# A gated recurrence whose candidate product goes from 32-bit operands to scaled 16-bit parts

## The chip, the cores and the metric

The program runs on one core of one Trainium2 chip. The metric is device time in microseconds (us) of that core; three runs of the kernel before gave a median of 473.18 us (472.92 to 473.23). TensorE is called PE below (its weight loads PEld), VectorE DVE, ScalarE ACT, GpSimd POOL, and the queue that issues the DMAs SP.

## What is computed

Input x has 64 sequences of 64 steps with 256 features; there is a condition vector of 256 features per sequence. First a gated recurrent layer runs over the 64 steps, with h the state (64 sequences x 256):

```
z  = sigmoid(x_t W_z + h U_z + vz)
r  = sigmoid(x_t W_r + h U_r + vr)
hh = tanh(x_t W + (r * h) U + vh)
h  = (1 - z) * h + z * hh
```

vz, vr and vh are the condition's products with C_z, C_r and C plus biases. Causal attention over each sequence's 64 states follows and is added to x. Then every token is scaled by a softmax weight taken over the sequences, and a mixture of 8 experts (the best 2 by a router, each a 256 x 256 layer) is added. Everything is in float32, so the kernel splits operands into a high and a low part where it multiplies in a cheaper type.

## The kernel before

The features lie on the 128 partitions, in KC = 2 halves (k for the half of the contraction, m for the half of the output); the 64 sequences are the columns. So a product inside the recurrence is 128x128 weights against 128x64 columns. The recurrence runs in rounds of eight steps, with two sets of three PSUM banks (parity 0 and 1) of four steps each: while the four steps of one set run, the input products x_t W of the next four steps are issued into the other set, as 36 matmuls of 256 columns (`input_terms`), nine in each step. They are called fills here; `issue(pieces, n)` issues the next n of them.

One step t of `scan_eight` on PE issues, in this order: 16 products of the 16-bit high part of h with both parts of U_r and U_z, 8 products of the low part of h (the reset gate's four first), three 16-bit products of 256 columns for the attention's projections (`issue_qvk`), FILL_FRONT = 1 fill, the candidate products, and the other eight fills. In the last four steps no fills are left, and `keep_busy` issues four matmuls on zeros instead. The candidate products are four, one for each k and m, of float32 `u_cand` with float32 `rh`; the trace shows each as two records.

The other engines of a step: ACT takes the two halves of the reset gate out of PSUM (L588, sigmoid, with the scale as a column operand `rz_scale`), the update gate (L592), and the two halves of the candidate (L595, tanh, no scale). DVE forms `rh` (reset times state) by halves (L901), `kept` (L905), and then from each half of the candidate `zc` (L909), the 16-bit `h_high` (L914), the float32 state `h` (L917) and the 16-bit `h_low` (L835). DVE issues them in the order zc 0, h_high 0, zc 1, h 0, h_high 1, h 1, h_low 0, h_low 1. The `kept` step and the jobs for other stages (splits of input and weights, ranges) lie between these. The engines are tied by counting semaphores, and each engine works through its list in the order in which it is written.

Before the first step the weights are prepared. SP loads the first two thirds of U (U_r and U_z) as one transfer of 512 KB into `u_raw`; a maximum over it on DVE (L772), a spread over the partitions by PE (L1239) and some small DVE steps give one power of two, `rz_scale`. ACT makes the high parts (`w_hi`, `u_rz[:, 0]`), DVE the low ones (`w_lo`, `u_rz[:, 1]`). The candidate's third of W is split without the scale; its third of U is loaded by itself, as float32 `u_cand`. Behind the last of these (L829) DVE takes the range of the attention's weights (L838), PE spreads it (L1404), issues twelve input products of the reset gate (L1370) and begins the first step that has a recurrent product (L1274).

Of the kernel before, what the change touches and what calls it, by code (L numbers as in the profile page):

```python
# [51 lines left out]
FILL_FRONT = 1  # L52
# [4 lines left out]
def adaln_attn_ffn_kernel(nc, xT_in, x_in, condT_in, w_in, u_in, c_in, gate_bias_in, wqvk_in, wo_in,  # L57
                          weT_in, be_in, wrT_in, br_in, out):
    ctx = ExitStack()
    with ctx:  # L60
# [47 lines left out]
        u_rz = sb("u_rz", [P, 2, KC, 2 * D], F16, early)  # L108
# [14 lines left out]
        u_cand = sb("u_cand", [P, KC, D], F32, scan)  # L123
# [9 lines left out]
        rh = sb("rh", [P, KC, B], F32, scan)  # L133
        kept = sb("kept", [P, KC, B], F32, scan)
# [40 lines left out]
        u_raw = rows[:, 2 * KC * GATES * D:2 * KC * (GATES + 1) * D].rearrange("p (n c) -> p n c", n=KC)  # L175
# [8 lines left out]
        s_u = sem("s_u")  # L184
# [67 lines left out]
        s_rh = sem("s_rh")  # L252
        s_zc = sem("s_zc")
# [110 lines left out]
        def _(sp):  # L364
# [8 lines left out]
            sp.dma_start(u_raw, u_v[:, :, 0:H_GATE * D]).then_inc(s_urz_raw, 16)  # L373
# [5 lines left out]
            sp.dma_start(u_cand[:], u_v[:, :, H_GATE * D:GATES * D]).then_inc(s_u, 16)  # L379
# [55 lines left out]
            sp.wait_ge(s_z, T)  # L435
# [81 lines left out]
        def _(act):  # L517
# [18 lines left out]
            for k in range(KC):  # L536
                act.wait_ge(s_w[k], 16)
                act.copy(w_hi[:, k, h_cols], w_raw[:, k, h_cols]).then_inc(s_whi, 1)
                if k == 0:
                    act.wait_ge(s_rz_scale, 1)  # L540
                act.activation(w_hi[:, k, z_cols], w_raw[:, k, z_cols], ACT.Copy,
# [11 lines left out]
            for m in range(KC):  # L553
                act.wait_ge(s_cgate, m + 1)
                act.activation(cand[:, m, :], gate_steps(H_GATE, 0, m)[:, 0], ACT.Tanh).then_inc(s_cand, 1)
# [27 lines left out]
            def scan_step(i, s):  # L583
# [168 lines left out]
        def _(dve):  # L752
# [21 lines left out]
            def bits(column):  # L774
# [23 lines left out]
            dve.tensor_scalar(gate_bias_row[:, 0:H_GATE * KC], gate_bias_row[:, 0:H_GATE * KC], rz_scale[:, 0:1], None,  # L798
                              ALU.mult).then_inc(s_vterm, 1)
# [3 lines left out]
            dve.tensor_tensor(v_rows[:, H_GATE * KC:], projected[:, H_GATE * KC:],  # L803
                              gate_bias_row[:, H_GATE * KC:].unsqueeze(2).to_broadcast([P, KC, B]),
                              ALU.add).then_inc(s_vterm, 1)
            dve.wait_ge(s_vterm, 1)
            dve.scalar_tensor_tensor(v_rows[:, 0:H_GATE * KC], projected[:, 0:H_GATE * KC], rz_scale[:, 0:1],
# [10 lines left out]
            for k in range(KC):  # L818
                dve.wait_ge(s_whi, k + 1)
                dve.tensor_tensor(w_lo[:, k, h_cols], w_raw[:, k, h_cols], w_hi[:, k, h_cols].bitcast(F32),  # L820
                                  ALU.subtract).then_inc(s_wsplit, 1)
# [75 lines left out]
            def scan_step(i, s):  # L897
                t = i * (2 * GS) + s
                for k in range(KC):
                    dve.wait_ge(s_r, t * KC + (k + 1) - KC)  # L900
                    dve.scalar_tensor_tensor(rh[:, k, :], reset[:, k, :], 1.0 / STATE_SCALE, state(s)[:, k, :],  # L901
                                             ALU.mult, ALU.mult).then_inc(s_rh, 1)
# [16 lines left out]
                weighed(0)  # L919
                high(0)  # L920
                weighed(1)
# [297 lines left out]
        def _(pe):  # L1219
# [47 lines left out]
            def candidate_product(parity, sl, m, k):  # L1267

                return pe.matmul(gate_steps(H_GATE, parity, m)[:, sl], u_cand[:, k, m * P:(m + 1) * P], rh[:, k, :],  # L1269
                                 start=False, stop=(k == KC - 1), skip_group_check=True)  # L1270
# [22 lines left out]
            def scan_eight(i, last_round, first=0):  # L1293
                for s in range(first, 2 * GS):
# [384 lines left out]
```

## Time and profile before

| | |
|---|---|
| median of three runs | 473.18 us |
| the profiled execution | 473.37 us |
| its span, first to last instruction | 471.6 us |
| PE busy, share of span | 449.8 us, 95% |
| PEld busy | 328.9 us, 70% |
| DVE busy | 341.9 us, 73% |
| ACT busy | 185.8 us, 39% |
| granted TensorE clock | 1.000 |

The recurrence lies between about 18 us and 236 us, the attention to about 300 us, the experts behind it to the end. A busy PE is not a PE at its peak: matmuls are pipelined, and the profile models their ends. An instruction's record on DVE or ACT is longer than the distance to the next one on the same engine, as neighbours overlap.

### The profile page before, as it was taken

Reading aid. Unit: us, or ns where it says so; the run is one execution under the profiler, and the core shown is the slowest. Engines: PE = TensorE matmul, PEld = TensorE weight load, DVE = VectorE, ACT = ScalarE, POOL = GpSimd, SP = SyncE. Lnnn points to the kernel's source line nnn. Section 1 sums busy time; section 2 is a strip of 40 time slices with the busy share of each in tenths; the row PEclk is TensorE's granted clock in tenths of the full one; section 3 lists DMA queues with packets and bytes.
Section 4 is the critical chain, followed back from the end, with each engine's and each line's share of the span. In section 5 each row is a group of like instructions: output and inputs, shape, how many; then the busy total and the mean of one; then the engine's idle time right before and its main releaser. Section 6 shows DMA issues by size and latency. Waiting matters only on the chain.

```text
span 471.6 us, 12261 instructions
## 1 busy us (share of the span) xinstructions
PE 449.8 (95%) x4225; PEld 328.9 (70%) x4228; DVE 341.9 (73%) x1237; ACT 185.8 (39%) x582; POOL 11.7 (2%) x40
## 2 busy tenths in 40 slices
PE   8899999999999999999988999899999999999996
PEld 4789898988989898998668887444444444444442
DVE  3877777777777777777757776499977776677766
ACT  2645556565656556564466775311000000100000
POOL 4000000000000000000000000020000000000000
PEclk9999999999999999999999999999999999999999
DMA  7391001000100100000020000001100000000000
GB/s 266 87 288 50 26 24 44 16 29 22 44 22 22 44 22 22 0 24 12 16 76 1 2 2 1 0 1 45 35 33 22 22 22 22 33 22 22 22 26 31
DMA packets 18232, 17.98 MB, mean 38 GB/s; under 512 B 2328, under 2 KB 17440, under 8 KB 18208
## 3 DMA queue, kind: packets, MB, share of 16 engines
q1 hardware_dynamic: 18208, 17.66, 11.7%
q8 instruction: 15, 0.25, 0.2%
q14 instruction: 9, 0.07, 0.0%
HBM read 13.33 MB, written 4.19 MB: 37 GB/s over the span
## 4 chain that ended last, share of the span: by engine, by line
PE 76%; DVE 12%; ACT 7%; issue 2%; DMA 1%; SPq 0%; DVEq 0%; POOL 0%; ACTq 0%; POOLq 0%
PE bank L1551 33%; PE bank L1269 14%; PE bank L1265 12%; PE bank L1274 8%; ACT reset L588 3%; DVE rh L901 3%; ACT probs L648 2%; DVE x1l L1003 2%; PE bank L1475 1%; DMA rows<-in_u 1%; PE bank L1290 1%; PE bank L1445 1%; PE bank L1564 1%; PE bank L1223 1%; DVE row_max L993 1%
## 5 line engine op out<-in xcount | busy, mean ns | idle before, releaser
L1551 PE MATMUL bank<-we_hi,x1h 128*128 128x512 f16 x256 | 97.4, 380 | 0.7 <-DVE acc_b L1170 0.4
L1551 PE MATMUL bank<-we_hi,x1l 128*128 128x512 f16 x256 | 97.0, 379 | 0.0
L1551 PE MATMUL bank<-we_lo,x1h 128*128 128x512 f16 x256 | 97.0, 379 | 0.0
L1170 DVE SCALAR_TENSOR_TENSOR acc_b<-bank,coef,acc_b 128x256 f32<-128x256 f32 x120 | 56.9, 478 | 27.0 <-ACT acc_b L676 26.9
L1269 PE MATMUL bank<-rh,u_cand 128*128 128x64 f32 x504 | 69.4, 281 | 6.1 <-DVE rh L901 3.3
L1269 PEld LDWEIGHTS bank<-rh,u_cand 128*128 128x128 f32 x504 | 61.0, 191 | 17.4 <-DVE rh L901 17.0
L909 DVE SCALAR_TENSOR_TENSOR zc<-cand,update 128x64 f32<-128x64 f32 x126 | 28.0, 222 | 46.0 <-ACT cand L595 46.0
L676 ACT COPY acc_b<-bank 128x256 f32<-128x256 f32 x32 | 11.7, 373 | 116.5 <-PE bank L1564 116.5
L1265 PE MATMUL bank<-seq_lo,w_hi 128*128 (+1 forms) x180 | 55.6, 309 | 0.0
L1265 PE MATMUL bank<-seq_hi,w_hi 128*128 (+1 forms) x180 | 55.6, 309 | 0.0
L588 ACT ACTIVATE reset<-bank,rz_scale 128x64 f32<-128x64 f32 x126 | 32.6, 310 | 48.1 <-PE bank L1274 48.1
L1265 PE MATMUL bank<-seq_hi,w_lo 128*128 (+1 forms) x180 | 50.5, 281 | 0.0
L595 ACT ACTIVATE cand<-bank 128x64 f32<-128x64 f32 x126 | 28.1, 223 | 50.3 <-PE bank L1269 50.3
L1551 PEld LDWEIGHTS bank<-we_hi,x1h 128*128 (+1 forms) x256 | 25.0, 98 | 30.9 <-DVE acc_b L1170 0.9
L1551 PEld LDWEIGHTS bank<-we_hi,x1l 128*128 (+1 forms) x256 | 25.0, 98 | 30.2
L1157 DVE SCALAR_TENSOR_TENSOR acc_a<-bank,coef,acc_a 128x256 f32<-128x256 f32 x90 | 42.9, 478 | 3.7 <-PE bank L1551 2.6
L1551 PEld LDWEIGHTS bank<-we_lo,x1h 128*128 (+1 forms) x256 | 25.1, 98 | 25.2
L1274 PE MATMUL bank<-h_high,u_rz 128*128 128x64 f16 x1008 | 40.6, 194 | 0.0
L1274 PEld LDWEIGHTS bank<-h_high,u_rz 128*128 128x128 f16 x1008 | 33.3, 98 | 3.5 <-DVE h_high L914 0.7
L1265 PEld LDWEIGHTS bank<-seq_hi,w_hi 128*128 128x128 f32 x180 | 34.0, 189 | 0.6
L1265 PEld LDWEIGHTS bank<-seq_hi,w_lo 128*128 128x128 f32 x180 | 34.3, 191 | 0.0
L1265 PEld LDWEIGHTS bank<-seq_lo,w_hi 128*128 128x128 f32 x180 | 34.3, 190 | 0.0
(215 smaller groups left out, 719.0 us busy)
## 6 DMA issues: line engine op xcount, KB each, us to landing
stage<-in_xT SPq DMA_DIRECT2D x16, 256.0 KB, 2.6
rows<-in_x SPq DMA_DIRECT2D x4, 1024.0 KB, 7.1
out<-acc_a SPq DMA_DIRECT2D x32, 128.0 KB, 1.7
we_stage<-in_weT SPq DMA_DIRECT2D x8, 256.0 KB, 2.9
rows<-in_c SPq DMA_DIRECT2D x1, 768.0 KB, 5.1
rows<-in_w SPq DMA_DIRECT2D x2, 384.0 KB, 6.7
rows<-in_u SPq DMA_DIRECT2D x1, 512.0 KB, 5.4
u_cand<-in_u SPq DMA_DIRECT2D x1, 256.0 KB, 7.2
```

What stands on the lines that cost most here:

```text
L588: act.activation(reset[:, m, :], gate_steps(R_GATE, parity, m)[:, sl], ACT.Sigmoid, scale=rz_scale[:, 1:2]).then_inc(s_r, 1)
L595: act.activation(cand[:, m, :], gate_steps(H_GATE, parity, m)[:, sl], ACT.Tanh).then_inc(s_cand, 1)
L648: last = act.activation(probs[:, g % 2, j], score_bank(g)[:, j * P:(j + 1) * P], ACT.Exp, bias=row_bias[:, tile], scale=float(HD) ** -0.5, ...
L676: act.copy(acc_b[:, p if place is None else place], bank[:, at:at + D]).then_inc(s_biased, 1)
L901: dve.scalar_tensor_tensor(rh[:, k, :], reset[:, k, :], 1.0 / STATE_SCALE, state(s)[:, k, :], ALU.mult, ALU.mult).then_inc(s_rh, 1)
L909: dve.scalar_tensor_tensor(zc[:, k, :], cand[:, k, :], STATE_SCALE, update[:, k, :], ALU.mult, ALU.mult).then_inc(s_zc, 1)
L1157: dve.scalar_tensor_tensor(even_sum, pair[:, 0:D], coef[:, bass.ds(j * E + 2 * q, 1)], rows[:, bass.ds(j * D, D)] if q == 0 else even_sum, ...
L1170: dve.scalar_tensor_tensor(odd_sum, pair[:, D:2 * D], coef[:, bass.ds(j * E + 2 * q + 1, 1)], odd_sum, ALU.mult, ALU.add).then_inc(s_pair_ ...
L1265: pe.matmul(dst, lhsT, rhs, start=False, stop=False, skip_group_check=True)
L1269: return pe.matmul(gate_steps(H_GATE, parity, m)[:, sl], u_cand[:, k, m * P:(m + 1) * P], rh[:, k, :], start=False, stop=(k == KC - 1), sk ...
L1274: return pe.matmul(gate_steps(gate, parity, m)[:, sl], u_rz[:, part, k, gate * D + m * P:gate * D + (m + 1) * P], state_part[:, k, sl_old] ...
L1551: last = pe.matmul(bank[:], x[:, bass.ds(j * D + k * P, P)], w[:, k, cols], start=(n == 0), stop=(n == KC * SPLITS - 1))
```

## The change

The candidate's third of U joins the other two: U is loaded as one transfer of 768 KB, one maximum over all of it gives one scale for the three gates, and `u_rz` holds a high and a low 16-bit part of all three. The candidate's W, its bias and its condition term get the scale too, and the candidate's tanh takes it off again, with `scale=rz_scale[:, 1:2]`. DVE forms reset times state twice by halves, once into 16 bits (`rh_high`) and once into float32 (`rh`), without the factor 1/64, and then their difference `rh_low` in 16 bits. PE multiplies `rh_high` with both parts of U and `rh_low` with the high part: 12 products of 16 bits for four of float32. Of a step's nine fills two stand ahead of the candidate products, two between those of `rh_high` and those of `rh_low`, five behind. On DVE the second `zc` moves ahead of the first `h_high`. The last load of rows waits for the last candidate in place of the last update gate.

```diff
-FILL_FRONT = 1
+FILL_FRONT = 2
+FILL_BETWEEN = 2
-        u_rz = sb("u_rz", [P, 2, KC, 2 * D], F16, early)
+        u_rz = sb("u_rz", [P, 2, KC, GATES * D], F16, early)
-        u_cand = sb("u_cand", [P, KC, D], F32, scan)
+        rh_high = sb("rh_high", [P, KC, B], F16, scan)
+        rh_low = sb("rh_low", [P, KC, B], F16, scan)
...
-            sp.dma_start(u_raw, u_v[:, :, 0:H_GATE * D]).then_inc(s_urz_raw, 16)
+            sp.dma_start(u_raw, u_v).then_inc(s_urz_raw, 16)
...
-            sp.dma_start(u_cand[:], u_v[:, :, H_GATE * D:GATES * D]).then_inc(s_u, 16)
...
-            sp.wait_ge(s_z, T)
+            sp.wait_ge(s_cand, T * KC)
             load_rows(3)
...
-                act.copy(w_hi[:, k, h_cols], w_raw[:, k, h_cols]).then_inc(s_whi, 1)
                 if k == 0:
                     act.wait_ge(s_rz_scale, 1)
+                act.activation(w_hi[:, k, h_cols], w_raw[:, k, h_cols], ACT.Copy,
+                               scale=rz_scale[:, 0:1]).then_inc(s_whi, 1)
...
-                    act.activation(cand[:, m, :], gate_steps(H_GATE, parity, m)[:, sl], ACT.Tanh).then_inc(s_cand, 1)
+                    act.activation(cand[:, m, :], gate_steps(H_GATE, parity, m)[:, sl], ACT.Tanh,
+                                   scale=rz_scale[:, 1:2]).then_inc(s_cand, 1)
...
             dve.wait_ge(s_vterm, 1)
+            dve.scalar_tensor_tensor(v_rows[:, H_GATE * KC:], projected[:, H_GATE * KC:], rz_scale[:, 0:1],
+                                     gate_bias_row[:, H_GATE * KC:].unsqueeze(2).to_broadcast([P, KC, B]),
+                                     ALU.mult, ALU.add).then_inc(s_vterm, 1)
...
-                    dve.scalar_tensor_tensor(rh[:, k, :], reset[:, k, :], 1.0 / STATE_SCALE, state(s)[:, k, :],
-                                             ALU.mult, ALU.mult).then_inc(s_rh, 1)
+                    dve.tensor_tensor(rh_high[:, k, :], reset[:, k, :], state(s)[:, k, :],
+                                      ALU.mult).then_inc(s_rh_high, 1)
+                    dve.tensor_tensor(rh[:, k, :], reset[:, k, :], state(s)[:, k, :], ALU.mult).then_inc(s_rh, 1)
+                for k in range(KC):
+                    dve.wait_ge(s_rh, t * KC + (k + 1) - KC)
+                    dve.tensor_tensor(rh_low[:, k, :], rh[:, k, :], rh_high[:, k, :],
+                                      ALU.subtract).then_inc(s_rh_low, 1)
...
                 weighed(0)
+                weighed(1)
                 high(0)
-                weighed(1)
                 full(0)
...
                     issue(pieces, FILL_FRONT)
                     for k in range(KC):
-                        pe.wait_ge(s_rh, t * KC + (k + 1) - KC)
+                        pe.wait_ge(s_rh_high, t * KC + (k + 1) - KC)
                         for m in range(KC):
                             if k == 0 and m == 1:
                                 pe.wait_ge(s_r, t * KC)
-                            last = candidate_product(parity, sl, m, k)
-                            if k == KC - 1:
-                                last.then_inc(s_cgate, 1)
-                    issue(pieces, FILL - FILL_FRONT + (SPLITS if first and parity == 0 else 0))
+                            for part in range(2):
+                                candidate_product(parity, sl, m, k, part, rh_high)
+                    issue(pieces, FILL_BETWEEN)
+                    for m in range(KC):
+                        for k in range(KC):
+                            if m == 0:
+                                pe.wait_ge(s_rh_low, t * KC + (k + 1) - KC)
+                            last = candidate_product(parity, sl, m, k, 0, rh_low)
+                        last.then_inc(s_cgate, 1)
+                    issue(pieces, FILL - FILL_FRONT - FILL_BETWEEN + (SPLITS if first and parity == 0 else 0))
```

## Rows read from the trace of the kernel before

**Rows 1.** Page, the chain that ended last, by engine.

```profile
PE 76%; DVE 12%; ACT 7%; issue 2%; DMA 1%; SPq 0%; DVEq 0%; POOL 0%; ACTq 0%; POOLq 0%
```

**Rows 2.** Timeline of one step: start us, us, engine, line, operation [idle before].

```profile
143.47 0.52 ACT L588 ACTIVATE reset<-bank,rz_scale 128x64 f32<-128x64 f32 x2 [0.31 <-PE bank L1274]
...
143.81 0.43 DVE L901 SCALAR_TENSOR_TENSOR rh<-reset,h 128x64 f32<-128x64 f32 x2
...
144.09 0.97 PEld L1269 LDWEIGHTS bank<-rh,u_cand 128*128 128x128 f32 x8 [0.27 <-DVE rh L901]
...
144.98 0.19 PEld L1265 LDWEIGHTS bank<-seq_lo,w_hi 128*128 128x128 f32 x1
...
145.01 0.45 ACT L595 ACTIVATE cand<-bank 128x64 f32<-128x64 f32 x2 [0.77 <-PE bank L1269]
...
145.27 0.23 DVE L909 SCALAR_TENSOR_TENSOR zc<-cand,update 128x64 f32<-128x64 f32 x1 [0.70 <-ACT cand L595]
...
145.53 0.22 DVE L914 TENSOR_TENSOR h_high<-zc,kept 128x64 f16<-128x64 f32 x1
...
145.67 0.22 DVE L909 SCALAR_TENSOR_TENSOR zc<-cand,update 128x64 f32<-128x64 f32 x1
...
145.81 0.19 PEld L1265 LDWEIGHTS bank<-seq_hi,w_lo 128*128 128x128 f32 x1
...
146.04 0.52 PEld L1274 LDWEIGHTS bank<-h_high,u_rz 128*128 128x128 f16 x16
...
146.21 0.36 DVE L835 TENSOR_TENSOR h_low<-h,h_high 128x64 f16<-128x64 f32 x2
...
146.49 0.36 PEld L1274 LDWEIGHTS bank<-h_low,u_rz 128*128 128x128 f16 x8
...
146.87 0.52 ACT L588 ACTIVATE reset<-bank,rz_scale 128x64 f32<-128x64 f32 x2 [0.34 <-PE bank L1274]
```

**Rows 3.** Timeline of one of the last four steps, in which no fills are left.

```profile
226.11 0.52 ACT L588 ACTIVATE reset<-bank,rz_scale 128x64 f32<-128x64 f32 x2 [0.83 <-PE bank L1274]
...
227.68 1.03 PE L1223 MATMUL bank<-zeros 128*128 128x512 bf16 x4
...
229.51 0.52 ACT L588 ACTIVATE reset<-bank,rz_scale 128x64 f32<-128x64 f32 x2 [1.41 <-PE bank L1274]
```

**Rows 4.** Timeline of PEld at the first step: 16-bit loads, then a fill's.

```profile
18.87 0.30 PEld L1274 LDWEIGHTS bank<-h_low,u_rz 128*128 128x128 f16 x8
...
19.10 0.19 PEld L1265 LDWEIGHTS bank<-seq_hi,w_hi 128*128 128x128 f32 x1
```

**Rows 5.** Groups by line: busy us, mean ns of one | idle before, releaser.

```profile
L588 ACT ACTIVATE reset<-bank,rz_scale 128x64 f32<-128x64 f32 x126 | 32.6, 310 | 48.1 <-PE bank L1274 48.1
...
L595 ACT ACTIVATE cand<-bank 128x64 f32<-128x64 f32 x126 | 28.1, 223 | 50.3 <-PE bank L1269 50.3
```

**Rows 6.** Single lines of ACT: duration ns min/median/max, first and last start us.

```profile
L541 ACT ACTIVATE w_hi<-rows,rz_scale x2: 507/507/507, 10.5 to 12.4; 128x256 fp32r<-128x256 f32 x2
...
L538 ACT CAST w_hi<-rows x2: 400/402/404, 9.7 to 12.1; 128x256 fp32r<-128x256 f32 x2
```

**Rows 7.** Timeline of the preparation, up to the first recurrent product.

```profile
7.73 1.22 DVE L772 TENSOR_REDUCE rz_range<-rows 128x1 f32<-128x1024 f32 x1 [6.47 <-DMA rows<-in_u]
8.75 0.62 ACT L532 CAST seq_hi<-stage 128x512 fp32r<-128x512 f32 x1 [6.41 <-DMA stage<-in_xT]
...
13.39 1.13 ACT L549 ACTIVATE u_rz<-rows,rz_scale 128x1024 f16<-128x1024 f32 x1
...
14.79 1.28 DVE L829 SCALAR_TENSOR_TENSOR u_rz<-rows,rz_scale,u_rz 128x1024 f16<-128x1024 f32 x1
...
15.98 0.55 DVE L838 TENSOR_REDUCE wq_range<-wqvk 128x1 f32<-128x384 f32 x1
...
18.41 0.52 PEld L1274 LDWEIGHTS bank<-h_high,u_rz 128*128 128x128 f16 x16
```

**Rows 8.** Windows: busy us (count) of PE, PEld, DVE, ACT, POOL, granted clock, DMA.

```profile
15.00:20.00 5.00, 3.54 (x46) 3.12 (x44) 3.98 (x13) 2.46 (x9) 0.00 (x0) 1.00 0.08 19
```

More of the change, by code:

```diff
@@ L174, in adaln_attn_ffn_kernel @@
         w_raw, c_raw = raw[:, 0:KC], raw[:, KC:2 * KC]
-        u_raw = rows[:, 2 * KC * GATES * D:2 * KC * (GATES + 1) * D].rearrange("p (n c) -> p n c", n=KC)
+        u_raw = rows[:, 2 * KC * GATES * D:3 * KC * GATES * D].rearrange("p (n c) -> p n c", n=KC)
         banks = [ctx.enter_context(nc.psum_tensor(f"bank{n}", [P, 512], F32)) for n in range(8)]
@@ L183, in adaln_attn_ffn_kernel @@
         s_w = [sem(f"s_w{k}") for k in range(KC)]
-        s_u = sem("s_u")
         s_stage = [sem("s_stage0"), sem("s_stage1")]
@@ L252, in adaln_attn_ffn_kernel @@
         s_rh = sem("s_rh")
+        s_rh_high = sem("s_rh_high")
+        s_rh_low = sem("s_rh_low")
         s_zc = sem("s_zc")
@@ L554, in _ @@
                 act.wait_ge(s_cgate, m + 1)
-                act.activation(cand[:, m, :], gate_steps(H_GATE, 0, m)[:, 0], ACT.Tanh).then_inc(s_cand, 1)
+                act.activation(cand[:, m, :], gate_steps(H_GATE, 0, m)[:, 0], ACT.Tanh,
+                               scale=rz_scale[:, 1:2]).then_inc(s_cand, 1)
             act.wait_ge(s_zgate, 1)
@@ L594, in scan_step @@
                     act.wait_ge(s_cgate, t * KC + (m + 1))
-                    act.activation(cand[:, m, :], gate_steps(H_GATE, parity, m)[:, sl], ACT.Tanh).then_inc(s_cand, 1)
+                    act.activation(cand[:, m, :], gate_steps(H_GATE, parity, m)[:, sl], ACT.Tanh,
+                                   scale=rz_scale[:, 1:2]).then_inc(s_cand, 1)
             def scan_eight(i, last_round=False):
@@ L797, in _ @@
             gate_bias_row = gate_bias[:].rearrange("p g m -> p (g m)")
-            dve.tensor_scalar(gate_bias_row[:, 0:H_GATE * KC], gate_bias_row[:, 0:H_GATE * KC], rz_scale[:, 0:1], None,
-                              ALU.mult).then_inc(s_vterm, 1)
+            dve.tensor_scalar(gate_bias_row, gate_bias_row, rz_scale[:, 0:1], None, ALU.mult).then_inc(s_vterm, 1)
             dve.wait_ge(s_vproj, 1)
@@ L819, in _ @@
                 dve.wait_ge(s_whi, k + 1)
-                dve.tensor_tensor(w_lo[:, k, h_cols], w_raw[:, k, h_cols], w_hi[:, k, h_cols].bitcast(F32),
-                                  ALU.subtract).then_inc(s_wsplit, 1)
+                dve.scalar_tensor_tensor(w_lo[:, k, h_cols], w_raw[:, k, h_cols], rz_scale[:, 0:1],
+                                         w_hi[:, k, h_cols].bitcast(F32), ALU.mult, ALU.subtract).then_inc(s_wsplit, 1)
                 dve.wait_ge(s_wz_hi, k + 1)
@@ L1265, in issue, with candidate_product @@
                         pe.matmul(dst, lhsT, rhs, start=False, stop=False, skip_group_check=True)
-            def candidate_product(parity, sl, m, k):
-                return pe.matmul(gate_steps(H_GATE, parity, m)[:, sl], u_cand[:, k, m * P:(m + 1) * P], rh[:, k, :],
-                                 start=False, stop=(k == KC - 1), skip_group_check=True)
+            def candidate_product(parity, sl, m, k, part, operand):
+                return pe.matmul(gate_steps(H_GATE, parity, m)[:, sl],
+                                 u_rz[:, part, k, H_GATE * D + m * P:H_GATE * D + (m + 1) * P], operand[:, k, :],
+                                 start=False, stop=False, skip_group_check=True)
             def gate_product(gate, parity, sl, m, k, part, state_part, sl_old):
@@ L1410, in _ @@
                         first_terms(R_GATE, m, k, w, x)
-            pe.wait_ge(s_u, 16)
             pe.wait_ge(s_u_rz, 2)
```

3 lines of the change are left out of this document (removed).

## The prediction

> **What bounds the kernel now.** Only the recurrence and the preparation before it change, so I read those two stretches. The chain of waits comes first: it puts 76% of the span on PE [rows 1], and read alone it says that cheaper products shorten every step. The timeline of one step tests that. Its period is 146.87 - 143.47 = 3.40 us, from reset gate to reset gate [rows 2]. PE works through candidate products, fills and gate products without a gap, and yet the low-part products, whose eight loads take 0.30 us when nothing holds them [rows 4], take 0.36 us here [rows 2]: they wait 0.06 us for h_low, which DVE finishes at 146.21 + 0.36 = 146.57, and the reset gate starts 0.30 us behind that. So the loop that closes last runs reset (ACT), rh (DVE), candidate products (PE), candidate (ACT), zc to h_low (DVE), low-part products (PE), reset; PE's own throughput is 0.06 us short of it. The last four steps are the second test: there PE has four matmuls on zeros instead of eight fills, and the period is still 229.51 - 226.11 = 3.40 us [rows 3]. What counts is therefore latency around that loop, and I split the step at the candidate: 145.01 - 143.47 = 1.54 us from reset to candidate, 1.86 us from candidate to the next reset [rows 2].
>
> **The change, part by part.** Times below are counted from the reset gate's start (R) or from the candidate's (C), in us.
>
> *Reset to candidate on DVE.* Unhindered neighbours on DVE start 0.135 apart: zc 1 at 145.67, h_low 0 at 146.21, three others between, 0.54 / 4 [rows 2]. A result that a DVE instruction waits for from its own engine takes 0.26 from start to start (zc 0 at 145.27, h_high 0 at 145.53). rh starts at R + 0.34 now; its second half, at R + 0.55, waits for the second reset (0.43 less 0.22). With the change there are six instructions in its place: rh_high 0 at 0.34, rh 0 at 0.475, rh_high 1 at 0.61, rh 1 at 0.745, rh_low 0 at 0.88, rh_low 1 at 1.015 (its wait for rh 1 gives 0.745 + 0.26, the same), done at 1.24.
>
> *Reset to candidate on PE.* A DVE result reaches PE 0.28 after its start (143.81 to 144.09), the 16-bit products go at 0.45 / 16 = 0.028 each (146.04 to 146.49) [rows 2]. So the first four rh_high products run from R + 0.62 to 0.73 and the second four from 0.89 to 1.00. Now the two fills of FILL_BETWEEN stand in the queue. A fill's load follows the load of a fill 0.12 later (seven distances from 144.98 to 145.81), but from the last fill's load to the first 16-bit product it is 146.04 - 145.81 = 0.23 [rows 2], and nothing else holds that product: h_high 0 was done at 145.75. Two fills thus take 0.12 + 0.23 = 0.35, as the first one's load, 0.19 long, has no long matmul in front of it to hide behind. The rh_low products can start at 1.00 + 0.35 = 1.35. Their operands would let the decisive one (m 0, k 1) go at 1.015 + 0.28 = 1.295; it goes at 1.35 + 0.03 = 1.38. From such a product to ACT's start it is 0.255: the low products begin at 18.87 unhindered, the third is at 18.93, and the loaded step gives h_low's end + 0.045 to + 0.30 [rows 2, 4]. The candidate starts at R + 1.63, against 1.54: +0.09. Without the fills it would be 1.55: +0.01. Bounds of the pinning by fills: none, and 0.09 + 0.05 if the first fill's load waits for the end of the products. I take 0.085, since each of its terms is a distance in a row. It counts in the 59 steps that have fills (t = 1 to 59): 5.0 us; the 0.01 I leave out.
>
> The PE time itself falls: four products of eight loads took 0.97 [rows 2], twelve take 0.34. That goes nowhere, since PE then waits for h_high.
>
> *The rule on weight loads.* The row shows that a fill's load starts only with its turn: eight 16-bit loads begin at 18.87, 0.028 apart, and the fill's comes at 19.10, 0.03 after the eighth [rows 4]. The Trainium skill ("TensorE: Matmul & The Clock Gate", Step-by-step: what each phase is for) says that PE pulls weight loads ahead of matmuls in flight, through a window of 64 entries. By it the fill's load would be done before the fill's turn, and the fills would not hold rh_low; that is rival 1.
>
> *Candidate to reset.* Two edits meet here. The tanh now has its scale as a column operand. The same shape with that operand takes 310 ns on ACT and without it 223 [rows 5]; a second pair that differs only in this gives 507 against 402 [rows 6]. So zc 0 starts at C + 0.34 as rh does behind reset, not at C + 0.26; the second half, as for reset, allows zc 1 at C + 0.55. The reordering saves something: h_high 0 follows zc 1 at once, at 0.69, and five more at 0.135 put h_low 1 at 1.36, done at 1.58. Before, h_low was done at 146.57 - 145.01 = 1.56. Net +0.025 per step; reorder alone would give -0.05, scale alone +0.08. Bounds: -0.05 (the scale costs nothing in tanh) and +0.08 (the order gains nothing). With 63 steps: +1.6 us. PE is free in time for it: the five fills behind end near C + 0.5, h_high 0 is due at C + 0.97.
>
> *ACT and DVE elsewhere in the step.* ACT's candidate pair grows from 0.45 to 0.52; the idle time before reset is 0.31 and 0.34 [rows 2], so its seeds and copies still fit. kept moves behind rh_low to R + 1.15 and is wanted at C + 0.69. DVE's jobs for other stages lie between h_low and rh as before.
>
> *Preparation.* Everything hangs on one chain: U lands, maximum, scale, conversions, u_rz's low part, range of the attention's weights, twelve input products, first step [rows 7]. The transfer grows by 256 KB; the 256 KB behind U landed 8.75 - 7.73 = 1.0 us after it, so +0.7 to 1.0, I take 0.8. The maximum grows by half of 1.22, less its fixed part: +0.55. The scaled bias must now be done before the candidate's term: 0 to 0.2, I take 0.1. On ACT one more scaled conversion on the path (+0.1 [rows 6]) and u_rz's high part half as long again (1.13 / 2, less the fixed part: +0.45) put its end 0.55 later; DVE's low part had 14.79 - (13.39 + 1.13) = 0.27 of slack, so it starts 0.3 later and lasts 0.55 longer: +0.85. What ran ahead of the scale (the candidate's W on ACT, ready before it) lost its cover: it now comes behind it, but DVE's copies into PSUM still cover it. Sum 2.3 us, bounds 1.5 and 3.2. SP issues one DMA less; its later loads are waited for by nothing in the first steps. The last load of rows is issued one candidate later, some 1 us; it carries the last quarter of the tokens, which the attention comes to last: nothing.
>
> *Sum.* +5.0 (fills) + 1.6 (scale and order) + 2.3 (preparation) = +8.9. The profiled execution took 473.37 (span 471.6 and 1.8 around it): 482.3. It lies 0.19 above the median of 473.18, so I predict 482.1.
>
> **Rivals.**
>
> 1. *The fills do not hold rh_low.* If their loads are ready, two fills take 0.24, the rh_low product goes at 1.295, and a step grows by 0.035: 63 x 0.035 + 2.3 = +4.5, 477.7. For it: the margin is under 0.1. Against: the distances in [rows 2, 4], in which no load came early. 0.18.
> 2. *Faster: PE's throughput sets the step after all.* Place: the stretch from candidate products to gate products, which the chain shows unbroken on PE [rows 1]. Price: 0.97 - 0.34 = 0.63 per step, 63 times, 39.7; with the preparation 473.2 - 39.7 + 2.3 = 435.8. It decides if h_low's wait of 0.06 were an artefact of the records; [rows 3] speaks against it, where PE's work is another and the period the same. 0.06.
> 3. *Neutral: fills do not hold, and tanh is not lengthened by the scale.* 63 x -0.045 + 2.3 = -0.5, 472.7. Against: two pairs of rows with the same 0.1 [rows 5, 6]. 0.05.
> 4. *PE's idle time costs the clock.* PE's work in a step falls to 36 x 0.028 + 3 x 0.11 + 9 x 0.12 = 2.4 of 3.5. At half the clock, 1.2 GHz, these 2.4 would be 4.8, 1.3 over the period: +82, about 560. The Trainium skill (the same page, Part 1: The HAM clock gate) says that the array's default is the half rate and activity releases it. Against: PE was busy 3.54 of 5.00 us in a stretch that kept 1.00, the 2.4 GHz level [rows 8]. 0.03; a shorter dip in the preparation, where PE waits longer, costs up to 1.5.
>
> **How the numbers follow.** The forecast has 0.68: its own bounds are 479 to 485.5. Range for 8 in 10: down to below rival 1 with a short preparation, 475.8, and up to 486. No change means within 0.2%, about 0.95 us, which is what runs of this kernel can tell. Faster: rival 2 and a third of rival 3, with something for what I don't see, 0.09. Same: the rest of rival 3, 0.04. Slower: 0.87.
>
> **What would show it.** The period from reset to reset near 3.50 with fills and near 3.42 in the last four steps; candidate at R + 1.63, with two fills' loads between the rh_high and rh_low products and the last load 0.23 before the rh_low one; candidate records of 310 ns; rh_low done at R + 1.24; first recurrent product at 20.7 instead of 18.41. I am wrong if the candidate starts 0.30 behind rh_low's end (rival 1), or if the period falls with PE's work.

## The result and the profile after

The changed kernel takes 483.00 us (median of four runs, 482.88 to 484.25) against 473.21 for the kernel before (four runs, 472.92 to 473.45): a ratio of 1.0211, interval 1.0197 to 1.0224, so 2.1% slower. The profiled execution took 482.88 with a span of 481.1; before, the span was 471.6.

The page of the changed kernel, its busy times by engine and its chain of waits, and below them two groups of its lines (busy us, mean ns of one, idle time before and what ended it):

```profile
PE 444.5 (92%) x4480; PEld 305.2 (63%) x4480; DVE 368.0 (76%) x1489; ACT 189.9 (39%) x582; POOL 11.8 (2%) x40
PE 70%; DVE 14%; ACT 9%; issue 4%; DMA 1%; ACTq 1%; SPq 0%; POOL 0%; DVEq 0%; POOLq 0%
L599 ACT ACTIVATE cand<-bank,rz_scale 128x64 f32<-128x64 f32 x126 | 32.8, 311 | 55.8 <-PE bank L1278 55.8
L1284 PEld LDWEIGHTS bank<-h_high,u_rz 128*128 128x128 f16 x1008 | 35.2, 98 | 28.9 <-DVE h_high L923 28.5
```

TensorE's work did fall: PE from 449.8 to 444.5 us, its weight loads from 328.9 to 305.2. DVE's rose from 341.9 to 368.0. The last line shows where the freed time is: the recurrent products now wait 28.5 us in all for `h_high`, where those of the kernel before waited 0.7. In the chain PE lost six points against [rows 1], and DVE, ACT and the issue rows took them.

One step of the changed kernel, the timeline (start us, duration us, engine, line, operation, idle time before it); it answers to [rows 2]:

```profile
146.04 0.52 ACT L592 ACTIVATE reset<-bank,rz_scale 128x64 f32<-128x64 f32 x2 [0.88 <-PE bank L1284]
...
146.39 0.23 DVE L905 TENSOR_TENSOR rh_high<-reset,h 128x64 f16<-128x64 f32 x1
...
146.67 0.44 PEld L1278 LDWEIGHTS bank<-rh_high,u_rz 128*128 128x128 f16 x8 [0.16 <-DVE rh_high L905]
...
146.94 0.35 DVE L910 TENSOR_TENSOR rh_low<-rh,rh_high 128x64 f16<-128x64 f32 x2
147.04 0.19 PEld L1274 LDWEIGHTS bank<-seq_hi,w_lo 128*128 128x128 f32 x1
...
147.16 0.19 PEld L1274 LDWEIGHTS bank<-seq_hi,w_hi 128*128 128x128 f32 x1
...
147.39 0.17 PEld L1278 LDWEIGHTS bank<-rh_low,u_rz 128*128 128x128 f16 x4
...
147.66 0.52 ACT L599 ACTIVATE cand<-bank,rz_scale 128x64 f32<-128x64 f32 x2 [0.84 <-PE bank L1278]
...
148.01 0.43 DVE L918 SCALAR_TENSOR_TENSOR zc<-cand,update 128x64 f32<-128x64 f32 x2 [0.51 <-ACT cand L599]
...
148.36 0.22 DVE L923 TENSOR_TENSOR h_high<-zc,kept 128x64 f16<-128x64 f32 x1
...
148.63 0.56 PEld L1284 LDWEIGHTS bank<-h_high,u_rz 128*128 128x128 f16 x16 [0.48 <-DVE h_high L923]
...
148.90 0.35 DVE L839 TENSOR_TENSOR h_low<-h,h_high 128x64 f16<-128x64 f32 x2
...
149.55 0.31 ACT L592 ACTIVATE reset<-bank,rz_scale 128x64 f32<-128x64 f32 x1 [0.27 <-PE bank L1284]
```

The period is 149.55 - 146.04 = 3.51 us, against 3.40. From reset to candidate it is 147.66 - 146.04 = 1.62 (before 1.54), from candidate to the next reset 1.89 (before 1.86); these are readings of one step each. `rh_low` is done at 147.29, but its products start at 147.39, behind the two fills. Two of the last four steps, where no fills are left, answer to [rows 3]:

```profile
231.80 0.52 ACT L592 ACTIVATE reset<-bank,rz_scale 128x64 f32<-128x64 f32 x2 [1.37 <-PE bank L1284]
...
233.35 0.52 ACT L599 ACTIVATE cand<-bank,rz_scale 128x64 f32<-128x64 f32 x2 [0.77 <-PE bank L1278]
...
235.24 0.52 ACT L592 ACTIVATE reset<-bank,rz_scale 128x64 f32<-128x64 f32 x2 [0.79 <-PE bank L1284]
```

Here the period is 3.44 and the candidate comes 1.55 behind the reset. And the preparation, which answers to [rows 7]:

```profile
8.01 1.75 DVE L777 TENSOR_REDUCE rz_range<-rows 128x1 f32<-128x1536 f32 x1 [6.74 <-DMA rows<-in_u]
...
14.56 1.56 ACT L552 ACTIVATE u_rz<-rows,rz_scale 128x1536 f16<-128x1536 f32 x1
...
16.15 1.82 DVE L833 SCALAR_TENSOR_TENSOR u_rz<-rows,rz_scale,u_rz 128x1536 f16<-128x1536 f32 x1
17.88 0.55 DVE L842 TENSOR_REDUCE wq_range<-wqvk 128x1 f32<-128x384 f32 x1
...
20.30 0.52 PEld L1284 LDWEIGHTS bank<-h_high,u_rz 128*128 128x128 f16 x16
```

The first recurrent product is at 20.30 against 18.41, 1.89 later. So the 9.5 us between these two profiles are, by the reset gates of the 63 steps: the first is 1.89 later (21.07 against 19.18), the way from the first to the last is 7.31 longer (221.03 against 213.72), and what follows the last is 0.3 longer.

### The profile page after: what moved, and what is told of

It reads as the page before. It is cut to its first block, busy times and chain, and to the rows that moved or that the text cites. A ratio compares the mean times of both kernels' runs of the same rounds, so it can differ in the third digit from the quotient of the medians.

```text
span 481.1 us, 13021 instructions
## 1 busy us (share of the span) xinstructions
PE 444.5 (92%) x4480; PEld 305.2 (63%) x4480; DVE 368.0 (76%) x1489; ACT 189.9 (39%) x582; POOL 11.8 (2%) x40
## 4 chain that ended last, share of the span: by engine, by line
PE 70%; DVE 14%; ACT 9%; issue 4%; DMA 1%; ACTq 1%; SPq 0%; POOL 0%; DVEq 0%; POOLq 0%
PE bank L1566 32%; PE bank L1284 12%; PE bank L1278 8%; PE bank L1274 7%; ACT cand L599 4%; PE bank L1300 4%; DVE zc L918 4%; ACT probs L653 2%; DVE h_high L923 2%; DVE x1l L1012 2%; PE bank L1490 1%; DMA rows<-in_u 1%; PE bank L1460 1%; PE bank L1579 1%; DVE row_max L1002 1%
## 5 line engine op out<-in xcount | busy, mean ns | idle before, releaser
L1284 PE MATMUL bank<-h_high,u_rz 128*128 128x64 f16 x1008 | 42.6, 194 | 15.8 <-DVE h_high L923 15.6
L1274 PE MATMUL bank<-seq_hi,w_lo 128*128 (+1 forms) x180 | 55.3, 307 | 0.0
L599 ACT ACTIVATE cand<-bank,rz_scale 128x64 f32<-128x64 f32 x126 | 32.8, 311 | 55.8 <-PE bank L1278 55.8
L1284 PEld LDWEIGHTS bank<-h_high,u_rz 128*128 128x128 f16 x1008 | 35.2, 98 | 28.9 <-DVE h_high L923 28.5
L1278 PE MATMUL bank<-rh_high,u_rz 128*128 128x64 f16 x504 | 34.2, 195 | 3.3 <-DVE rh_high L905 3.2
L905 DVE TENSOR_TENSOR rh_high<-reset,h 128x64 f16<-128x64 f32 x126 | 28.0, 222 | 7.2 <-ACT reset L592 6.0
```

The costliest lines, as they stand in the source:

```text
L905: dve.tensor_tensor(rh_high[:, k, :], reset[:, k, :], state(s)[:, k, :], ALU.mult).then_inc(s_rh_high, 1)
L1274: pe.matmul(dst, lhsT, rhs, start=False, stop=False, skip_group_check=True)
L1278: return pe.matmul(gate_steps(H_GATE, parity, m)[:, sl], u_rz[:, part, k, H_GATE * D + m * P:H_GATE * D + (m + 1) * P], operand[:, k, :], ...
L1284: return pe.matmul(gate_steps(gate, parity, m)[:, sl], u_rz[:, part, k, gate * D + m * P:gate * D + (m + 1) * P], state_part[:, k, sl_old] ...
```

## Experiments

Nine of the eleven kernels change the kernel after or the kernel before in one or two places, two of them (own load, all gates constant) in several. This table holds the two parts that the prediction's sum is made of, as medians over the steps of each profile, read from the starts of the reset and candidate gates, and the times:

| kernel | reset to candidate | candidate to reset | period | time, us | ratio to before (interval) |
|---|---|---|---|---|---|
| before | 1.55 | 1.85 | 3.40 | 473.2 | |
| after | 1.62 | 1.89 | 3.51 | 483.0 | 1.0211 (1.0197 to 1.0224) |
| after, no fills between | 1.55 | 1.89 | 3.43 | 478.4 | 1.0111 (1.0087 to 1.0135) |
| after, one fill between | 1.55 | 1.89 | 3.43 | 478.6 | 1.0122 (1.0105 to 1.0139) |
| after, constant scale | 1.62 | 1.73 | 3.35 | 472.7 | 1.0000 (0.9988 to 1.0012) |
| after, DVE's old order | 1.62 | 1.94 | 3.56 | 486.6 | 1.0284 (1.0267 to 1.0301) |
| before, DVE's new order | 1.55 | 1.82 | 3.36 | 470.9 | 0.9945 (0.9928 to 0.9963) |
| before, scaled tanh | 1.55 | 1.94 | 3.49 | 479.0 | 1.0120 (1.0103 to 1.0137) |
| after, more work on PE | 1.62 | 1.89 | 3.51 | 483.9 | 1.0226 (1.0209 to 1.0243) |
| after, constant scale, no fills between | 1.55 | 1.73 | 3.28 | 468.7 | 0.9899 (0.9882 to 0.9915) |
| after, constant scale, own load | 1.55 | 1.73 | 3.27 | 466.6 | 0.9858 (0.9841 to 0.9875) |
| the same, all gates constant | 1.47 | 1.73 | 3.20 | 460.2 | 0.9724 (0.9708 to 0.9741) |
| before, new order, two fills in front | 1.55 | 1.82 | 3.36 | 470.8 | 0.9950 (0.9934 to 0.9967) |

In all thirteen profiles the reset gate starts 0.30 us (median) behind the end of the second `h_low`: the loop closes at the same place in each of them.

### Do the fills between hold rh_low?

```diff
-FILL_BETWEEN = 2
+FILL_BETWEEN = 0
```

> The kernel after with no fills between the rh_high and rh_low products (2 ahead, 7 behind). Theory (the two fills' exposed loads hold the rh_low products): the candidate starts at R + 1.55 instead of 1.62, the period of a step falls from 3.51 to 3.43 as in the last four steps, 59 steps x -0.08 = -4.7: 478.3. Rival (the longer chain on DVE, six instructions in place of two, makes the loss and the fills are hidden): no change, 483.0.

Timeline of one of its steps (the reset gate is at 144.00):

```profile
145.16 0.28 PEld L1278 LDWEIGHTS bank<-rh_low,u_rz 128*128 128x128 f16 x4
...
145.54 0.32 ACT L599 ACTIVATE cand<-bank,rz_scale 128x64 f32<-128x64 f32 x1 [0.77 <-PE bank L1278]
```

478.4 us, 4.6 below the kernel after. The two fills have moved behind the low products, these start as soon as the first `rh_low` is there, and the candidate comes at 1.54 (145.54 - 144.00) in place of 1.62. Nothing else in the step has moved: the whole effect is in the first column of the table.

```diff
-FILL_BETWEEN = 2
+FILL_BETWEEN = 1
```

> The kernel after with one fill between (2 ahead, 6 behind). Theory: one fill takes 0.23 from its load to the next 16-bit product, so the decisive rh_low product could go at R + 1.00 + 0.23 + 0.03 = 1.26, ahead of its operands at 1.295: as without fills, 478.3. Rival (each fill costs its share, 0.04 per step): half of the gain, 480.6.

Timeline of PEld (the reset gate is at 142.77, the candidate at 144.32):

```profile
143.77 0.19 PEld L1274 LDWEIGHTS bank<-seq_hi,w_lo 128*128 128x128 f32 x1
144.00 0.22 PEld L1278 LDWEIGHTS bank<-rh_low,u_rz 128*128 128x128 f16 x4
```

478.6 us: one fill costs nothing that can be told from none. This is what a threshold looks like. With no fill the low products start 145.16 - 144.89 = 0.27 behind the start of `rh_low` on DVE, with one 144.00 - 143.67 = 0.33, with two 147.39 - 146.94 = 0.45. The second of them decides. Its half of `rh_low` comes 0.135 behind the first and the product itself 0.03 behind the first product, so 0.10 can hide: the 0.06 of one fill do, of the 0.18 of two 0.08 show. The load of the first fill comes at 143.77, behind the eight 16-bit loads, not before them. The Trainium skill ("TensorE: Matmul & The Clock Gate", Step-by-step: what each phase is for) says that TensorE pulls weight loads ahead of matmuls in flight. In these traces the fill's load starts 0.03 behind the eighth 16-bit load and no earlier (147.04 after, 143.77 here). So the gap is the load and the fill, 0.23 from 143.77 to 144.00, and not the fill alone.

### What does the scale as a column operand cost?

```diff
-                                   scale=rz_scale[:, 1:2]).then_inc(s_cand, 1)
+                                   scale=2.0 ** -17).then_inc(s_cand, 1)
```

The same edit stands at the candidate of the first step.

> The kernel after with the tanh's scale as a constant in the instruction, the power of two that these inputs give, in place of the column operand; everything else is as it was, but the kernel then fits only these inputs. Theory: the record of the candidate falls from 311 to about 223 ns, zc 0 starts 0.08 earlier, and with the new order on DVE 0.075 per step is gained: 63 x -0.075 = -4.7, 478.3. Rival (a scale costs in either form, or the time is tanh's own): no change.

This missed: 472.7 us, 10.3 below the kernel after and level with the kernel before, where 4.7 of gain were expected. Its group of the candidate gate, and its step (the reset gates are at 140.35 and 143.69):

```profile
L599 ACT ACTIVATE cand<-bank 128x64 f32<-128x64 f32 x126 | 21.3, 221 | 55.8 <-PE bank L1278 55.8
...
141.97 0.34 ACT L599 ACTIVATE cand<-bank 128x64 f32<-128x64 f32 x2 [0.84 <-PE bank L1278]
...
142.22 0.36 DVE L918 SCALAR_TENSOR_TENSOR zc<-cand,update 128x64 f32<-128x64 f32 x2 [0.42 <-ACT cand L599]
...
142.50 0.22 DVE L923 TENSOR_TENSOR h_high<-zc,kept 128x64 f16<-128x64 f32 x1
```

Read the durations of the pairs. One candidate record takes 221 ns in place of 311: `zc` 0 starts 142.22 - 141.97 = 0.25 behind the candidate, not 148.01 - 147.66 = 0.35. That is the first 0.09 to 0.1 us, which was counted (as 0.08). The pair takes 0.34 in place of 0.52, so the second half follows the first by 0.34 - 0.22 = 0.12, not by 0.52 - 0.31 = 0.21. In the new order `h_high` 0 waits behind `zc` 1, which needs that second half, so it comes 0.28 behind `zc` 0, not 0.35. That is a second 0.07, and it was not counted. The two are 0.16 a step, in the table's second column; 63 x 0.16 = 10.1, nearly the whole of the 10.3. The Trainium skill ("ScalarE: Activation LUTs", What ACT_TABLE_LOAD costs) says that each per-partition pointer operand adds about 93 ns to an activation. The traces agree, 90 ns, and the distance to the next activation grows by as much, from 0.12 to 0.21.

To see why the second part was not there before the change, the same operand was put into the kernel before (`ones` is a column of ones):

```diff
-                    act.activation(cand[:, m, :], gate_steps(H_GATE, parity, m)[:, sl], ACT.Tanh).then_inc(s_cand, 1)
+                    act.activation(cand[:, m, :], gate_steps(H_GATE, parity, m)[:, sl], ACT.Tanh,
+                                   scale=ones[:, 0:1]).then_inc(s_cand, 1)
...
+            act.wait_ge(s_const, 5)
```

> The kernel before with a column of ones as the scale of the tanh, nothing else. Theory: the record grows from 223 to 310 ns and 0.075 per step is lost; the distance between the two halves is set by PE here (0.24 between their products), so the operand costs only its latency: 63 x 0.075 = +4.7, 477.8. What the constant scale gave in the kernel after (10.3 us, twice that) is then latency plus the wider distance of two scaled records that PE releases together. Rival (the operand costs as much in either kernel): +10, 483.

```profile
140.80 0.54 ACT L595 ACTIVATE cand<-bank,ones 128x64 f32<-128x64 f32 x2 [0.77 <-PE bank L1272]
...
141.14 0.23 DVE L912 SCALAR_TENSOR_TENSOR zc<-cand,update 128x64 f32<-128x64 f32 x1 [0.79 <-ACT cand L595]
...
141.40 0.22 DVE L917 TENSOR_TENSOR h_high<-zc,kept 128x64 f16<-128x64 f32 x1
141.54 0.22 DVE L912 SCALAR_TENSOR_TENSOR zc<-cand,update 128x64 f32<-128x64 f32 x1
```

479.0 us, and +0.09 from candidate to reset: only the first part. Two things keep the second part away here. The first is DVE's order. In the old order `h_high` 0 does not wait for `zc` 1: it starts 141.40 - 141.14 = 0.26 behind `zc` 0 with the operand as without it (145.53 - 145.27 [rows 2]), and `zc` 1 comes 0.40 behind `zc` 0 in both, although the second half would allow it some 0.17 earlier. So the spacing of the halves is not on the path at all. The same holds for the kernel after in the old order (below): there too `h_high` 0 starts 0.26 behind `zc` 0. The second is PE. The second half starts 0.54 - 0.31 = 0.23 behind the first, as it did at 0.45 - 0.22 = 0.23 [rows 2, 5]: the float32 products release the halves that far apart, a little more than the 0.21 that ACT needs with the operand. The four low products of the kernel after load within 0.17, two for each half, so they release the halves about 0.06 apart. There, and with the new order, the spacing of ACT sets when `h_high` 0 can start. What the operand costs in the kernel before with the new order was not run; by the 0.23 and 0.21 it would be the first part alone.

### What is DVE's order worth?

The order in which DVE takes the second `zc` was undone in the kernel after, and made alone in the kernel before:

```diff
                 weighed(0)
-                weighed(1)
                 high(0)
+                weighed(1)
                 full(0)
```

> The kernel after with DVE's order of before (zc 0, h_high 0, zc 1). Theory: h_low is done 0.05 later in each step, 63 x 0.05 = +3.2: 486.2. Rival (the new order costs, since h_high 0 waits behind zc 1 and PE stands idle ahead of the gate products): a gain, about 480.

Timeline of the kernel after with the old order:

```profile
146.55 0.23 DVE L918 SCALAR_TENSOR_TENSOR zc<-cand,update 128x64 f32<-128x64 f32 x1 [0.52 <-ACT cand L599]
...
146.81 0.23 DVE L923 TENSOR_TENSOR h_high<-zc,kept 128x64 f16<-128x64 f32 x1
...
146.95 0.22 DVE L918 SCALAR_TENSOR_TENSOR zc<-cand,update 128x64 f32<-128x64 f32 x1
```

486.6 us, 0.05 more from candidate to reset. `h_high` 0 waits 0.26 from the start of `zc` 0, for the result of its own engine, and DVE starts nothing else in that time; in the new order `zc` 1 stands there.

```diff
                 weighed(0)
-                high(0)
                 weighed(1)
+                high(0)
                 full(0)
```

> The kernel before with DVE's new order alone (zc 0, zc 1, h_high 0). Theory: h_low is done 0.05 earlier per step, and PE, 0.06 short of being the bound, just lets it through: 63 x -0.05 = -3.1, 470.0. Rival (PE's throughput holds the step): no change, 473.0.

```profile
140.57 0.45 DVE L909 SCALAR_TENSOR_TENSOR zc<-cand,update 128x64 f32<-128x64 f32 x2 [0.70 <-ACT cand L595]
...
140.94 0.22 DVE L914 TENSOR_TENSOR h_high<-zc,kept 128x64 f16<-128x64 f32 x1
```

470.9 us: 0.04 less from candidate to reset, where 0.05 was expected. `h_high` 0 now comes 0.37 behind `zc` 0, as it waits behind `zc` 1, whose half of the candidate PE releases 0.22 to 0.23 behind the first. Made alone, this edit gains 0.5%.

### Does PE's work count at all?

Two matmuls on zeros of 512 columns behind the fills of each step that has fills:

```diff
                     issue(pieces, FILL - FILL_FRONT - FILL_BETWEEN + (SPLITS if first and parity == 0 else 0))
+                    if more:
+                        for _ in range(2):
+                            pe.matmul(banks[3 * (1 - parity)][:], zeros[:, 0:P], zeros[:], start=False, stop=False,
+                                      skip_group_check=True)
```

> The kernel after with two more matmuls on zeros (512 columns, added into a bank as zeros) behind the fills of each step that has fills: 0.43 us more of PE's work per step. Theory (latency bounds the step, PE waits 0.48 for h_high): no change, 483.0. Rival (PE's throughput counts): 59 x 0.43 = +25, 508.

```profile
145.16 0.61 PE L1382 MATMUL bank<-zeros 128*128 128x512 bf16 x2
...
145.59 0.56 PEld L1284 LDWEIGHTS bank<-h_high,u_rz 128*128 128x128 f16 x16 [0.32 <-DVE h_high L923]
```

483.9 us, and the period stays at 3.51. In the profiled execution (483.37 against 482.88) the first reset gate is 0.79 later (21.86 against 21.07), as U landed 0.78 later in it, and the way from there to the last one is 0.30 shorter; so no part of the difference is shown to come from the added work. Four such matmuls took 1.03 us [rows 3] and two take 0.61, so one is (1.03 - 0.61) / 2 = 0.21 and PE does 0.42 more in each step. From 145.16 that is 145.58, just ahead of `h_high`'s products. So at least 0.42 of a step's 3.51 us were slack of PE, and less work there brings nothing.

### From the causes to a faster kernel

Both causes removed at once, by the two edits above:

```diff
-FILL_BETWEEN = 2
+FILL_BETWEEN = 0
...
-                                   scale=rz_scale[:, 1:2]).then_inc(s_cand, 1)
+                                   scale=2.0 ** -17).then_inc(s_cand, 1)
```

> The kernel after with both steps undone that cost: no fills between, and the tanh's scale as a constant; the preparation stays. Theory: the two gains add, as one lies between reset and candidate and the other between candidate and reset: 483.0 - 10.3 - 4.6 = 468.1, a period of 3.27. Rival (one hides behind the other, as on parallel paths): 472.

468.7 us: the two gains add up, 1.55 and 1.73 in the table. The change's 16-bit products are thus worth something once their second half is let through: the kernel before took 470.9 with the new order alone.

A version that keeps one fill between and gives the candidate a scale of its own, known when the kernel is written, so that its third of U needs no maximum and can come by itself, behind the first state:

```diff
-FILL_BETWEEN = 2
+FILL_BETWEEN = 1
+U_CAND = 256.0
+H_SCALE = U_CAND * STATE_SCALE
...
-            sp.dma_start(u_raw, u_v).then_inc(s_urz_raw, 16)
+            sp.dma_start(u_raw[:, :, 0:H_GATE * D], u_v[:, :, 0:H_GATE * D]).then_inc(s_urz_raw, 16)
...
+            sp.dma_start(u_raw[:, :, H_GATE * D:], u_v[:, :, H_GATE * D:]).then_inc(s_u, 16)
...
-                                   scale=rz_scale[:, 1:2]).then_inc(s_cand, 1)
+                                   scale=1.0 / H_SCALE).then_inc(s_cand, 1)
...
+            act.wait_ge(s_u, 16)
+            act.activation(u_rz[:, 0, :, H_GATE * D:], u_raw[:, :, H_GATE * D:], ACT.Copy, scale=U_CAND).then_inc(s_u_cand, 1)
```

> From the kernel after: the candidate gets constant powers of two (256 for U, 64 for the state) in place of the scale found from the data, so tanh's scale is a constant and holds any weights of U below 255; its third of U has its own load and is split behind the first state, off the path, and the maximum is taken over the other two thirds as in the kernel before; one fill between, six behind. Theory: 10.3 from the tanh as the constant scale gave, 4.6 from the fills, 1.9 from the preparation: 483.0 - 16.8 = 466.2. Rival (the gains overlap, PE or DVE bounds at 3.35): 468 to 471.

466.6 us, faster than both kernels. Against the kernel after: the first reset gate at 19.31 in place of 21.07, 1.76 us, and from there to the last one 206.64 in place of 221.03, 14.39; together 16.15 of the 16.4 measured. The price is generality: the 16-bit parts hold only entries of U up to 255 in size.

The same with constants for all three gates; the maximum over U, its spread over the partitions and the steps that form the scale go:

```diff
-                                   scale=rz_scale[:, 1:2]).then_inc(s_r, 1)
+                                   scale=1.0 / H_SCALE).then_inc(s_r, 1)
...
-            dve.tensor_reduce(rz_range[:, 0:1], u_raw[:, :, 0:H_GATE * D], mybir.AxisListType.XY, ALU.max,
-                              apply_absolute_value=True).then_inc(s_rz_range, 1)
```

> From the kernel with the constant scale for the candidate and its own load: all three gates get constant powers of two (256 for U, 64 for the state), so the sigmoids' scale is a constant too, and the maximum over U, its spread and the scale steps are gone; it holds weights of U below 255. Theory: reset's record falls by 0.085 and its first half is what the six instructions on DVE start from, 63 x -0.085 = -5.4; the preparation loses some 2.8 of its chain, but the weights W land at 9.7, so I count 1 to 2.5: 466.6 - 5.4 - 1.7 = 459.5 (458.5 to 460.5). Rival (the operand's cost lies with tanh alone): 465.

```profile
131.65 0.34 ACT L598 ACTIVATE reset<-bank 128x64 f32<-128x64 f32 x2 [0.88 <-PE bank L1267]
...
131.91 0.22 DVE L894 TENSOR_TENSOR rh_high<-reset,h 128x64 f16<-128x64 f32 x1
...
133.11 0.34 ACT L605 ACTIVATE cand<-bank 128x64 f32<-128x64 f32 x2 [0.95 <-PE bank L1261]
```

460.2 us, the fastest. The reset gate's pair takes 0.34 as well, `rh_high` starts 0.26 behind it in place of 0.35, and the candidate comes at 1.46. The wider spacing of the reset halves costs nothing more there, as DVE has `rh` 0 to do in between and takes `rh_high` 1 at 0.54 (132.19), before that at 0.63: the 0.09 of the operand's latency, once (0.07 by the medians of the table). The first reset gate comes 1.51 earlier (17.80), and from there to the last one it is 201.75 in place of 206.64, 4.89 less: the 6.4 between these two kernels.

The last kernel is the one before with the new order and one more fill in front, to see whether the period of 3.36 is PE's:

```diff
-FILL_FRONT = 1
+FILL_FRONT = 2
...
                 weighed(0)
-                high(0)
                 weighed(1)
+                high(0)
```

> The kernel before with DVE's new order and two fills ahead of the candidate products (seven behind). With the new order alone the period was 3.36 where 3.345 was expected, and the low-part loads took 0.32 instead of 0.36, so PE was nearly the bound. Theory: a fill moved into PE's wait for rh takes 0.12 off the stretch behind, the period falls to 3.345: 470.9 - 0.9 = 470.0. Rival (the 3.36 is DVE's): 470.9.

470.8 us against 470.9 with one fill in front: no difference, so the rival of this expectation came and not its theory. A fill more in front takes PE's work from behind the candidate products, where it would have to matter if PE set the period. Even in the kernel before, PE's throughput was not what a step waited for.

## Why the prediction was right, and where its steps were not

Forecast 482.1, measured 483.0, by the mechanism that was named: the loop of latencies around reset, DVE, candidate and DVE sets the step, not PE.

- **What bounds the kernel.** Held. From [rows 2] PE was 0.06 us short of setting the step; the run with more work on PE and the one with two fills in front show it without that margin of reading.
- **Fills between, 0.085 a step, 5.0 in all.** Held: 0.07 (1.62 against 1.55), and 4.6 when they are taken out. The details that were to show it are in the timeline: the loads of two fills between the products, and 147.39 - 147.16 = 0.23 from the last one's to the `rh_low` product's.
- **Scale and order, net 0.025 a step, 1.6 in all.** The net held, 0.04, and so did the row of starts behind it: `zc` 0 at 0.35, `h_high` 0 at 0.69 to 0.70 and the end of `h_low` 1 at 1.59 behind the candidate, against 0.34, 0.69 and 1.58. The two terms taken alone held in the kernel before: +0.09 for the scale and -0.04 for the order, as the two runs on it show. What failed is the step that took them as independent. In the new order the second half is on the path, and the scale costs 0.16 in the kernel after, as it also widens ACT's spacing there. The lower bound, -0.05 for a tanh that the scale does not lengthen, is -0.12 by the run with the constant (1.73 against 1.85). It passed over a gain that the 16-bit products bring and the scale takes away again: halves that leave PE about 0.06 apart in place of 0.23. The two cancel in the sum, so the sum did not show it; a run that undoes one part did.
- **PE's freed time goes nowhere.** Held: 28.5 us of waits for `h_high` in the groups of the page, 0.7 before.
- **Preparation, 2.3.** Measured 1.89 in this pair of profiles; the first recurrent product at 20.30 was forecast for 20.7. From U's landing on, the chain grew by 1.61: the maximum took 0.53 more (0.55 forecast), the conversions 0.81 (0.85), and the way from the scale to the condition term 0.27 in place of 0.1, since the scaled bias now stands ahead of it. The transfer's term cannot be read from one pair. U landed 8.01 - 7.73 = 0.28 later here, not 0.8, but the landing moves by up to 1 us between executions of the same preparation. The maximum over U starts when U is there; this is it in the run on the kernel before with the scaled tanh:

```profile
7.34 1.22 DVE L775 TENSOR_REDUCE rz_range<-rows 128x1 f32<-128x1024 f32 x1 [6.07 <-DMA rows<-in_u]
```

And in the run on the kernel after with more work on PE:

```profile
8.79 1.75 DVE L777 TENSOR_REDUCE rz_range<-rows 128x1 f32<-128x1536 f32 x1 [7.53 <-DMA rows<-in_u]
```

Over the four profiles with the old preparation it starts at 7.58 in the mean (7.21 to 8.05), over the seven with the new one at 8.30 (7.89 to 8.88): 0.7 later, near the 0.8. With the 1.61 that is 2.3.
- **The last four steps, near 3.42.** 3.43 for each of the three distances between them (3.44 between the two rows above), candidate at 1.55.
- **Not in the sum.** The sum gave 8.9 against 9.5 of span. Of the 62 distances between reset gates 47 grew by 0.10 to 0.12. Five steps, one in a round, have five small jobs of DVE for another stage ahead of `rh_high`; they take 3.79 or 3.80 against 3.58 or 3.59, 0.21 more and not 0.11: +0.5. One step of that kind takes 4.05 against 3.58 (below): +0.35. Three of the last round grew by 0.14 to 0.18: +0.15. The first three gave 0.04 back in place of losing 0.33: -0.37. These three differ from one execution to the next (together 11.50 here, 10.75 with one fill between, 11.18 with more work on PE), so this last term is mostly chance. With all of these the forecast 6.6 between the first and the last reset gate becomes 7.2; measured are 7.31.

**The rivals.** Rival 1 (the fills do not hold `rh_low`) falls by the 0.07 and by the fill's load, which waits for its turn. Rival 2 (PE's throughput) falls with the run that adds work to PE. Rival 3 needed a tanh that the scale does not lengthen; its records are 311 ns. The run that makes both of its conditions true, no fills between and a constant scale, took 468.7 and not the 472.7 of the rival: its price has the same bound in it that failed above. Rival 4 (the clock) did not come in the steps: the profile of the changed kernel has a granted clock of 1.00 over its span, the 2.4 GHz level. The shorter dip in the preparation that it mentions is there in the profile of the kernel with the constant scale. Its windows, with the busy us and counts of PE, PEld, DVE, ACT and POOL, the granted clock, the share of DMA and GB/s:

```profile
9.00:10.00 1.00, 0.00 (x0) 0.00 (x0) 1.00 (x1) 0.60 (x1) 0.32 (x1) 1.00 1.02 393
...
11.00:12.00 1.00, 1.00 (x6) 1.00 (x7) 0.80 (x6) 0.23 (x1) 0.00 (x0) 0.50 0.20 59
...
14.00:15.00 1.00, 1.00 (x8) 0.86 (x7) 1.00 (x3) 1.00 (x3) 0.00 (x0) 1.00 0.00 0
```

PE had stood idle from 9 to 10, while DVE took the maximum; then the clock fell to 0.50, the 1.2 GHz level, and was back by 14. In that profile the first reset gate came at 21.61, 0.54 later than in the changed kernel's. U landed 0.26 later in it; the other 0.28 lie between the maximum's start and the first recurrent product, 12.57 in place of 12.29, and are what the dip can have cost. Four other profiles with the new preparation have such a dip. This way takes 12.29 in one of them, 12.47 and 12.76 in two, and 13.48 in the one whose dip lies right ahead of the first products and over them. Of the four runs of the changed kernel three show a granted clock of 0.996, so it dipped there too, at a place that is not on record; two of these took 483.07 and 482.92, against 482.88 without it.

## What to carry to other kernels

Split a step at the points where the engines hand over, and price a change by what it does to each of these distances; busy time that falls on an engine with slack brings nothing. The price of an operand is two prices, the latency of one instruction and the distance to the next, and whether the second is paid depends on whether the next engine's order puts the later instruction on the path, and on what else spaces the two: undo one part of a change on the kernel after and make it alone on the kernel before, and see whether the two agree. A transfer's landing should be read from several profiles before a term of a sum is judged by it. Work put between two dependent products is free only up to the time at which the second one's operands are ready, its own weight load counted with it.

## What the runs showed that was not expected

- A column operand for the scale makes an activation of 128x64 out of PSUM 90 ns longer (311 against 221) and sets the next one 0.21 behind it in place of 0.12. Together that is 0.16 a step in the kernel after, more than both fills cost.
- One step of the changed kernel takes 4.05 us (reset gate at 71.26). Its timeline beside the same place of an ordinary step of that kind:

```profile
71.67 0.15 DVE L889 TENSOR_SCALAR we_inverse<-we_range 128x1 int32 x1
72.14 0.23 DVE L905 TENSOR_TENSOR rh_high<-reset,h 128x64 f16<-128x64 f32 x1 [0.32 <-ACT reset L592]
...
100.27 0.15 DVE L889 TENSOR_SCALAR we_inverse<-we_range 128x1 int32 x1
...
100.49 0.22 DVE L905 TENSOR_TENSOR rh_high<-reset,h 128x64 f16<-128x64 f32 x1
```

`rh_high` starts at 72.14, though the reset pair had ended at 71.78 and DVE was idle for 0.32. The profile puts the wait down to the reset gate, which does not explain it. The same step is longer in the seven other kernels that have the change with a scale column for the reset gate, but not in the one with constants for all gates (3.46), nor in the three made from the kernel before. What holds it stays open; it costs 0.25 us beside the others of its kind.
